# Latent attention on TensorE: values and ones as the stationary operand of the weighing, in two column halves

## The chip, the cores and the metric

One Trainium2 chip; the program runs on 8 of its cores, each on its own two of the 16 sequences, with no traffic between the cores. A core has TensorE (matrix multiply; PE in the profile), VectorE (DVE), ScalarE (ACT), GpSimd (POOL) and SyncE (SP). The metric is the device time in microseconds (us) of the slowest core.

## The reference

The model is a chain of four attention or scan layers, each followed by a feed-forward layer, over 16 sequences of 256 tokens of width 128. The change lies in the second attention, with 16 heads of 64:

```
h = layernorm(x) * ln_scale + ln_bias
c_q, c_kv = h @ w_down_q.T, h @ w_down_kv.T            # 64 wide
q, k, v = (c_q @ w_up_q.T, c_kv @ w_up_k.T, c_kv @ w_up_v.T), 16 heads of 64
q, k = rope(q), rope(k)
attn = softmax(q @ k.T / 8)                            # no mask, 256 x 256 a head
out = (attn @ v) @ w_out.T + residual
```

The result of `out` is added and normalised into the x that the next layer reads. All tensors are float32.

## The kernel before

A core holds two sequences (S = 2) of T = 256 tokens. `latent_attention` (L1126) builds one instruction program for each engine; their order is written out by hand, and engines wait for each other by semaphores only. The 16 heads of a sequence are worked on as 8 groups of two (NJ = 8, HPC = 2), so there are NG = 16 groups g, and the loop of each engine runs over STEPS = 19 steps c. In step c TensorE works on several groups at different stages:

- `project` (L1372) raises the latents of group c to q, k and their swapped copies for rope; VectorE multiplies them with the tables (`product`, L1555), GpSimd adds, ScalarE rounds (`high`), VectorE and GpSimd take the low parts (`q_low`, L1562).
- `maximum` (L1399, two a step) makes the scores of group c - 1 for one head at a time, query rows on the partitions, in bank 2; VectorE reduces them to the negated maximum (`maximum`, L1567). One bank serves both, so the next `maximum` of TensorE waits for the reduction before it. Every second step the maxima are turned (`turn_maxima`).
- `scores` (L1419) makes the scores of group c - 3 turned, keys on the partitions, in row halves of the array, one head in rows 0 to 63 and one in rows 64 to 127; ScalarE takes the exponential of each head into `pt` (`exp`, L1302), six buffers of [128 keys, 2 x 256].
- In every second step two groups are weighed (`weighed_at`, L1244), the groups c - 4 and c - 3. `weigh(g, u)` (L1438) handles one head: for each of two blocks of 128 queries the exponentials are stationary (128 keys x 128 queries) and the values move, 64 columns and a 65th of ones, so that the softmax's sum comes out as a 65th column. Both key blocks accumulate. A group is 8 matmuls, each of which is two records in the trace (fp32 goes in two passes). VectorE's `normalise(g)` (L1574) inverts the four sums of a row (128x4) and multiplies (128x256) into `o`, tokens on the partitions.
- `turn_heads` (L1453) transposes four blocks of `o` once for two groups into a bank, ScalarE copies them to `ot` (`turned`, L1315), and `output` (L1472) multiplies `ot` with `wout`. The first sequence's output stands in step 15 (OUT0), the second's behind the loop: for the pairs 0 and 1 before the last turning, for the pairs 2 and 3 behind it. Around the weighings of a step stand `turn_maxima` and the early projections of the next group, in the order weigh, turn, project, weigh, project.

In the steps before the last, the values of the second sequence are made in bank 3, which the turnings of the first sequence use too. Behind the last output matmul the tail (`Tail`, L66) takes statistics, normalises and turns x for the next layer. The first sequence's tail runs inside the loop, in steps 16 to 18: VectorE's statistics stand behind the normalisings of step 16.

Of the kernel before, what the change touches and what calls it, by code (L numbers as in the profile page):

```python
# [12 lines left out]
ALU = mybir.AluOpType  # L13
# [106 lines left out]
class Program:  # L120
# [1005 lines left out]
    def latent_attention(self, sb):  # L1126
# [17 lines left out]
        DV = DH + 1  # L1144
# [13 lines left out]
        va = sb("va", [P, KC, H, DV])  # L1158
# [26 lines left out]
        def late_gpsimd(pool):  # L1185
            split_up(pool, range(2, NUP))
            pool.memset(va[:, :, :, DH:DV], 1.0)
# [6 lines left out]
        def main():  # L1194
# [6 lines left out]
            ot, qk = chunks[:, 0:NJ, :], chunks[:, NJ:NJ + RT, :]  # L1201
# [11 lines left out]
            rec, o = sb("rec", [P, KC, HPC]), sb("o", [P, KC, H, DH])  # L1213
            bQK, bM, bMISC, bST, bPV, bPRE, bLAT = (0, 1), 2, 3, (4, 5), (6, 7), 4, (5, 6)

            bOT, bOUT = (3, 3, 3, 3, 0, 0, 2, 0), (3, 1)
# [11 lines left out]
            ot_ps, ot_kept, chain = sem("outT_ready"), sem("outT_kept"), sem("dve_chain")  # L1228
# [20 lines left out]
            def turned_at(c):  # L1249

                g = c - SCORE_LAG - 5
                return g // 2 if 0 <= g < NG - 2 and g % 2 == 0 else None

            LAST_TURNS = (NG // 2 - 2, NG // 2 - 1)
# [38 lines left out]
            def scalar(act, ahead):  # L1293
# [20 lines left out]

                def turned(w):  # L1315
                    i = w // (NJ // 2)
                    act.wait_ge(ot_ps, w + 1)
                    if i:
                        act.wait_ge(tail[0].y_ps, 1)
                    j = 2 * w % NJ  # L1320
                    act.activation(ot[:, j:j + 2, :], ps[bOT[w]][:].rearrange("p (j t) -> p j t", j=2),
                                   ACT.Copy).then_inc(ot_kept, 1)

                for c in range(STEPS):
# [15 lines left out]
                    for i, k, half in values_at(c):  # L1340
                        act.wait_ge(v_ps, values_before(i, k, half) + 1)
                        if i:
                            act.wait_ge(pv_done, (half + 1) * H // 2)
                        bank = bMISC if i else bPV[k]
                        act.activation(va[:, k, half * 8:(half + 1) * 8, 0:DH], ps[bank][:].rearrange("p (h d) -> p h d", d=DH),
                                       ACT.Copy).then_inc(v_kept, 1)
                    if turned_at(c) is not None:
                        turned(turned_at(c))
                    if c == LOW0:
                        tail[0].act(act)  # L1350
                turned(LAST_TURNS[0])
                ahead(act)
                turned(LAST_TURNS[1])
                tail[1].act(act)

            def tensor(pe, ahead):
                issued = {"values": 0, "turns": 0}
# [27 lines left out]
                def values(i, k, half):  # L1385
                    if i:
                        pe.wait_ge(v_kept, values_before(i, k, half))
                        pe.wait_ge(ot_kept, issued["turns"])
# [4 lines left out]
                    issued["values"] += 1  # L1393
# [44 lines left out]
                def weigh(g, u):  # L1438
                    i, h, n = g // NJ, 2 * (g % NJ) + u, 2 * g + u
                    pe.wait_ge(exp_done, n + 1)  # L1440
                    if u == 0:

                        pe.wait_ge(v_kept, values_before(i, KC - 1, h // 8 if i else 1) + 1)
                        if g >= 2:
                            pe.wait_ge(on_done, g - 1)
                    for t in range(KC):
                        out = ps[bPV[g % 2]][:, (t * HPC + u) * DV:(t * HPC + u + 1) * DV]
                        for k in range(KC):
                            m = nc.tensor.matmul(out, pt[:, n % NP, k * T + t * P:k * T + (t + 1) * P], va[:, k, h, :],  # L1449
                                                 start=(k == 0), stop=(k == KC - 1))  # L1450
                    m.then_inc(pv_done, 1)

                def turn_heads(w):  # L1453
                    i = w // (NJ // 2)
                    pe.wait_ge(on_done, 2 * w + 2)
                    if i == 0:
                        pe.wait_ge(v_kept, issued["values"])
# [994 lines left out]
```

## Time and profile before

| | us |
|---|---|
| median of 3 runs | 537.15 (536.3 to 537.74) |
| the profiled execution | 535.38 |
| its span, slowest core (core 6) | 533.6 |
| spans of the 8 cores | 530.6 to 533.6, granted clock 0.906 to 0.921 |

| engine | busy us | share of the span | instructions |
|---|---|---|---|
| PE, matmuls | 448.8 | 84% | 2310 |
| PEld, weight loads | 325.7 | 61% | 2310 |
| DVE | 402.3 | 75% | 775 |
| ACT | 239.6 | 45% | 418 |
| POOL | 211.8 | 40% | 197 |

The span runs from the first to the last instruction of a core. Busy shares are means over stages with different limits; the second attention lies between 103 and 219 us of the span.

### The profile page before, as it was taken

The page shows a single profiled execution, that of the slowest core. Times are in us where ns is not written, and L with a number is a line of the kernel's source. Part 1 is how long each engine was busy: PE and PEld are TensorE (multiplying, and loading weights), DVE is VectorE, ACT ScalarE, POOL GpSimd, SP SyncE. Part 2 cuts the span into 40 slices and gives each one's busy share as a digit, 9 for nine tenths or more (in the row PEclk, how much of TensorE's full clock was granted, in tenths as well). Part 3 has the DMA queues.
Part 4 walks back from the last instruction along what each step waited for, and adds up shares of the span by engine and source line. Part 5 has one row for each costly group of instructions (what it writes and reads, how often), then busy time and mean ns, then how long its engine had stood idle before and what let it go on. Part 6 is the DMA issues. An engine that isn't in the chain of part 4 may idle for free. (4 is left out here: it accounts for less than half of the span.)

```text
span 533.6 us, 6884 instructions; the slowest of 8 cores (530.6 to 533.6 us)
## 1 busy us (share of the span) xinstructions
PE 448.8 (84%) x2310; PEld 325.7 (61%) x2310; DVE 402.3 (75%) x775; ACT 239.6 (45%) x418; POOL 211.8 (40%) x197
## 2 busy tenths in 40 slices
PE   8978889878999999799999647887788797976774
PEld 6756556667988998577777312222466574754463
DVE  4796488667777642597887759999689999875695
ACT  2440645035344425377774385555066653240430
POOL 2872114325444324134553236777213463231131
PEclk8788699999999999799999857999989998995598
DMA  6820200130000000233400500000032200000000
GB/s 152 220 94 2 79 1 1 37 88 0 1 1 1 2 1 21 80 92 105 131 0 1 140 0 0 1 0 1 0 124 79 94 11 0 1 1 1 0 2 20
DMA packets 10875, 21.14 MB, mean 40 GB/s; under 512 B 3060, under 2 KB 5720, under 8 KB 10776
## 3 DMA queue, kind: packets, MB, share of 16 engines
q1 hardware_dynamic: 10376, 18.72, 11.9%
q0 software_dynamic: 320, 1.84, 1.5%
q8 instruction: 18, 0.29, 0.3%
q10 hardware_dynamic: 144, 0.15, 0.1%
q14 instruction: 17, 0.14, 0.1%
HBM read 20.44 MB, written 0.26 MB: 39 GB/s over the span
## 5 line engine op out<-in xcount | busy, mean ns | idle before, releaser
L1101 DVE TENSOR_TENSOR f_hl<-bank,f_hh 128x512 fp32r<-128x512 f32 x92 | 63.0, 689 | 3.1 <-ACT f_hh L847 0.6
L792 POOL TENSOR_TENSOR f_w_l<-f_w_in,f_w_h 128x1024 fp32r<-128x1024 f32 (+1 forms) x19 | 41.6, 2188 | 47.1 <-ACT f_w_h L818 47.1
L805 POOL TENSOR_TENSOR f_acc<-f_acc,f_tmp 128x512 f32<-128x512 f32 x20 | 25.8, 1288 | 68.2 <-DVE f_tmp L1053 68.2
L1092 DVE CAST f_hh<-bank 128x512 fp32r<-128x512 f32 x69 | 47.4, 687 | 6.9 <-PE bank L62 4.6
L211 PE MATMUL bank<-still 128*128 128x256 bf16 x370 | 49.0, 290 | 3.2 <-PEq L205 2.1
L1696 POOL TENSOR_TENSOR m_hc<-m_h,m_cs 128x512 f32<-128x512 f32 x32 | 40.6, 1269 | 24.6 <-DVE m_h L1854 24.6
L60 PE MATMUL bank<-f_hh,f_w_h 128*128 128x512 f32 x92 | 41.4, 449 | 8.3 <-DVE f_hl L1101 8.3
L1778 PE MATMUL bank<-m_hc,idF 128*128 128x512 f32 x64 | 37.1, 669 | 10.1 <-POOL m_hc L1696 10.0
L211 PEld LDWEIGHTS bank<-still 128*128 128x128 bf16 x370 | 38.0, 104 | 11.0 <-issue 3.6
L838 ACT ACTIVATE bank<-bank 128x512 f32<-128x512 f32 x52 | 30.3, 584 | 31.0 <-PE bank L62 30.9
L1281 POOL TENSOR_TENSOR a_up_in<-a_up_in 128x256 f32<-128x256 f32 x32 | 23.0, 729 | 49.2 <-DVE a_up_in L1560 49.0
L1854 DVE TENSOR_TENSOR_SCAN m_h<-bank,m_dbu 128x512 f32<-128x512 f32 x32 | 38.9, 1218 | 0.0
L62 PE MATMUL bank<-f_hl,f_w_h 128*128 128x512 f32 x92 | 37.0, 403 | 0.0
L61 PE MATMUL bank<-f_hh,f_w_l 128*128 128x512 f32 x92 | 36.7, 399 | 0.0
L838 ACT ACTIVATE bank<-bank,f_b 128x512 f32<-128x512 f32 x40 | 26.4, 659 | 15.9 <-PE bank L62 14.8
L1734 ACT ACTIVATE bank<-m_delta,m_a 128x510 f32<-128x510 f32 x32 | 22.1, 690 | 23.5 <-DVE m_h L1854 23.2
L1449 PE MATMUL bank<-a_va,a_pt 128*128 128x65 f32 x256 | 30.9, 275 | 0.0
L1449 PEld LDWEIGHTS bank<-a_va,a_pt 128*128 128x128 f32 x256 | 29.8, 192 | 0.9
L1306 ACT ACTIVATE a_pt<-bank 128x512 f32<-128x512 f32 x32 | 18.7, 595 | 24.9 <-PE bank L1434 24.9
L60 PEld LDWEIGHTS bank<-f_hh,f_w_h 128*128 128x128 f32 x92 | 17.6, 191 | 19.5 <-DVE f_hl L1101 11.6
L1778 PEld LDWEIGHTS bank<-m_hc,idF 128*128 128x128 f32 x64 | 10.0, 195 | 30.6 <-POOL m_hc L1696 30.2
L1571 DVE TENSOR_REDUCE a_negm<-bank 128x2 f32<-128x512 f32 x32 | 22.1, 690 | 6.7 <-PE bank L1408 6.3
(382 smaller groups left out, 1161.1 us busy)
## 6 DMA issues: line engine op xcount, KB each, us to landing
f_w_in<-in_f_w SPq DMA_DIRECT2D x19, 512.0 KB, 4.0
a_up_in<-in_a_up SPq DMA_DIRECT2D x5, 512.0 KB, 10.4
f_w_in<-in_f_w SPq DMA_DIRECT2D x8, 256.0 KB, 5.0
m_sel<-in_m_sel POOLq DMA_DIRECT2D x1, 1024.0 KB, 8.7
f_sel<-in_f_sel POOLq DMA_DIRECT2D x3, 256.0 KB, 8.1
f_w_in<-in_f_w SPq DMA_DIRECT2D x1, 576.0 KB, 3.6
a_cs<-in_a_cs SPq DMA_DIRECT2D x2, 256.0 KB, 8.2
a_wout<-in_a_wout SPq DMA_DIRECT2D x1, 512.0 KB, 11.8
```

The lines of the kernel that those rows point to most:

```text
L60: nc.tensor.matmul(out, wh, xh, start=start, stop=False)
L61: nc.tensor.matmul(out, wl, xh, start=False, stop=False)
L62: return nc.tensor.matmul(out, wh, xl, start=False, stop=stop)
L211: self.nc.tensor.matmul(bank[:, 0:T], self.still[:, 0:P], self.still[:], start=True, stop=True)
L792: pool.tensor_tensor(w_l[:, e % WR, :], w_in[:, e % RAW, :], w_h[:, e % WR, :].bitcast(F32), ALU.subtract).then_inc(w_low, 1)
L838: act.activation(hidden, hidden, act_fn, bias=b1[:, k:k + 1] if biases else 0.0).then_inc(h_act, 1)
L1092: v.tensor_copy(hh[:, k % HR, :], hidden).then_inc(h_high, 1)
L1101: v.tensor_tensor(hl[:, k % HR, :], hidden, hh[:, k % HR, :].bitcast(F32), ALU.subtract).then_inc(h_split, 1)
L1449: m = nc.tensor.matmul(out, pt[:, n % NP, k * T + t * P:k * T + (t + 1) * P], va[:, k, h, :], start=(k == 0), stop=(k == KC - 1))
L1696: pool.tensor_tensor(hc[:, q % RC, :], h[:, q % RH, :], cs[:, n % 2, :], ALU.mult).then_inc(hc_done, 1)
L1778: nc.tensor.matmul(ps[bY[k]][:], self.idF[:], hc[:, q % RC, :], start=(n == 0), stop=(n == NST - 1)).then_inc(sum_done, 1)
L1854: v.tensor_tensor_scan(h[:, q % RH, :], dA[q % RA], dbu[:, q % RD, :], 0.0, ALU.mult, ALU.add).then_inc(h_done, 1)
```

## The change

The operands of the weighing change places. For group g, each head's values of a key block (128 keys x 64) are now stationary, head 0 in the array's columns 0 to 63, head 1 in 64 to 127, and the exponentials move (256 queries). The result has the 2 x 64 head dimensions on the partitions and the queries in the columns: it is what `turn_heads` made. Four more matmuls with a stationary 128 x 64 tile of ones give the sums, each repeated over the 64 rows of its head, in the other half of the bank. The reciprocal is taken of that half and multiplied onto the first, straight into `ot`. `turn_heads`, ScalarE's `turned`, the column of ones in `va`, `o` and the semaphores between them are gone; the second sequence has its own `ot`. At the end six eighths of the second sequence's output are issued ahead of the last weighing, and the last two eighths behind it.

```diff
@@ tensor
-                def weigh(g, u):
-                    i, h, n = g // NJ, 2 * (g % NJ) + u, 2 * g + u
-                    pe.wait_ge(exp_done, n + 1)
-                    if u == 0:
-                        pe.wait_ge(v_kept, values_before(i, KC - 1, h // 8 if i else 1) + 1)
-                        if g >= 2:
-                            pe.wait_ge(on_done, g - 1)
-                    for t in range(KC):
-                        out = ps[bPV[g % 2]][:, (t * HPC + u) * DV:(t * HPC + u + 1) * DV]
-                        for k in range(KC):
-                            m = nc.tensor.matmul(out, pt[:, n % NP, k * T + t * P:k * T + (t + 1) * P], va[:, k, h, :],
-                                                 start=(k == 0), stop=(k == KC - 1))
+                def weigh(g):
+                    i, j, half = g // NJ, g % NJ, g % NJ // (NJ // 2)
+                    pe.wait_ge(exp_done, 2 * g + 2)
+                    pe.wait_ge(v_kept, values_before(i, KC - 1, half if i else 1) + 1)
+                    if g >= 2:
+                        pe.wait_ge(on_done, g - 1)
+                    for part in range(2):
+                        cols = slice(part * T, (part + 1) * T)
+                        for k in range(KC):
+                            for u, rows in enumerate(HEAD_ROWS):
+                                v_or_one = ones[:] if part else va[:, k, HPC * j + u, :]
+                                m = nc.tensor.matmul(ps[bPV[g % 2]][rows, cols], v_or_one, pt[:, (2 * g + u) % NP, k * T:(k + 1) * T],
+                                                     start=(k == 0), stop=(k == KC - 1))
                     m.then_inc(pv_done, 1)
-                def turn_heads(w):
...
@@ the last steps
                     if c == STEPS - 1:
                         tail[0].pe(pe)
-                        for w in (turned_at(c), LAST_TURNS[0]):
-                            turn_heads(w)
                     for n, y in enumerate(weighed_at(c)):
-                        for u in range(HPC):
-                            weigh(y, u)
+                        if y == NG - 1:
+                            ahead(pe)
+                            for t in range(KC):
+                                output(1, t, range(PAIRS - 1))
+                        weigh(y)
...
-                ahead(pe)
                 for t in range(KC):
-                    output(1, t, range(PAIRS - 2))
-                turn_heads(LAST_TURNS[1])
-                for w in (PAIRS - 2, PAIRS - 1):
-                    for t in range(KC):
-                        output(1, t, (w,))
+                    output(1, t, (PAIRS - 1,))
@@ scalar
-                        act.wait_ge(pv_done, n - NP + 1)
+                        act.wait_ge(pv_done, (n - NP) // 2 + 1)
@@ vector
                 def normalise(g):
                     i, j = divmod(g, NJ)
-                    dve.wait_ge(pv_done, 2 * g + 2)
-                    heads = ps[bPV[g % 2]][:, 0:KC * HPC * DV].rearrange("p (t u e) -> p t u e", t=KC, u=HPC)
+                    dve.wait_ge(pv_done, g + 1)
                     if g:
                         dve.wait_ge(on_done, g)
-                    v.reciprocal(rec[:], heads[:, :, :, DH]).then_inc(rec_done, 1)
+                    v.reciprocal(rec[:], ps[bPV[g % 2]][:, T:2 * T]).then_inc(rec_done, 1)
                     dve.wait_ge(rec_done, g + 1)
-                    if i:
-                        dve.wait_ge(ot_ps, j // 2 + 1)
-                    v.tensor_tensor(o[:, :, HPC * j:HPC * (j + 1), :], heads[:, :, :, 0:DH],
-                                    rec[:].unsqueeze(3).broadcast_to([P, KC, HPC, DH]), ALU.mult).then_inc(on_done, 1)
+                    v.tensor_tensor(ot[i][:, j, :], ps[bPV[g % 2]][:, 0:T], rec[:], ALU.mult).then_inc(on_done, 1)
```

## Rows read from the trace of the kernel before

**Rows 1.** Windows, two pairs of steps: us, PE, PEld, DVE, ACT, POOL busy, PEclk, DMA, GB/s
```profile
131.58:141.50 9.92, 9.78 (x87) 8.79 (x86) 7.42 (x15) 3.67 (x10) 4.60 (x7) 1.00 0.01 2
173.22:183.87 10.65, 10.52 (x94) 9.60 (x93) 7.51 (x15) 4.86 (x13) 4.62 (x7) 1.00 0.01 3
```

**Rows 2.** Groups by line and shape, second attention: busy us, mean ns, idle before
```profile
L1449 PE MATMUL bank<-a_va,a_pt 128*128 128x65 f32 x256 | 30.9, 275 | 0.0
...
L1468 PE MATMUL bank<-idF,a_o 128*128 128x128 f32 x32 | 4.6, 272 | 0.0
```

**Rows 3.** Timeline of VectorE over one pair: start us, duration us, instruction, idle before
```profile
143.54 0.18 DVE L1580 RECIPROCAL a_rec<-bank 128x4 f32<-128x4 f32 x1 [1.24 <-PE bank L1449]
143.76 0.42 DVE L1584 TENSOR_TENSOR a_o<-bank,a_rec 128x256 f32<-128x256 f32 x1
144.24 0.69 DVE L1560 TENSOR_TENSOR a_up_in<-bank,a_cs 128x512 f32<-128x512 f32 x1
145.97 0.18 DVE L1580 RECIPROCAL a_rec<-bank 128x4 f32<-128x4 f32 x1 [1.04 <-PE bank L1449]
146.18 0.42 DVE L1584 TENSOR_TENSOR a_o<-bank,a_rec 128x256 f32<-128x256 f32 x1
146.53 0.68 DVE L1560 TENSOR_TENSOR a_up_in<-bank,a_cs 128x512 f32<-128x512 f32 x1
147.12 0.68 DVE L1571 TENSOR_REDUCE a_negm<-bank 128x2 f32<-128x512 f32 x1
...
148.39 0.69 DVE L1571 TENSOR_REDUCE a_negm<-bank 128x2 f32<-128x512 f32 x1
149.53 1.29 DVE L1560 TENSOR_TENSOR a_up_in<-bank,a_cs 128x512 f32<-128x512 f32 x2 [0.44 <-PE bank L1382]
150.74 0.68 DVE L1571 TENSOR_REDUCE a_negm<-bank 128x2 f32<-128x512 f32 x1
...
152.01 0.69 DVE L1571 TENSOR_REDUCE a_negm<-bank 128x2 f32<-128x512 f32 x1
153.94 0.18 DVE L1580 RECIPROCAL a_rec<-bank 128x4 f32<-128x4 f32 x1 [1.24 <-PE bank L1449]
```

**Rows 4.** Groups by line and shape of VectorE, whole span: its other reciprocals
```profile
L592 DVE RECIPROCAL a_rec<-a_den 128x16 f32<-128x16 f32 x4 | 1.0, 250 | 0.1
L2097 DVE RECIPROCAL f_rscale<-f_scale 128x44 f32<-128x44 f32 x2 | 0.9, 428 | 0.1
...
L2025 DVE RECIPROCAL a_rec<-bank 128x32 f32<-128x32 f32 x2 | 0.7, 351 | 0.2 <-PE bank L1981 0.2
```

**Rows 5.** Timeline of TensorE: fp32 matmuls moving 256 columns, and matmuls in row halves
```profile
19.83 3.40 PE L471 MATMUL bank<-a_prod,idF 128*128 128x256 f32 x15
...
204.05 0.30 PE L1434 MATMUL bank<-a_QH,a_KL 64*128 64x256 f32 x2
204.17 0.30 PE L1434 MATMUL bank<-a_QL,a_KH 64*128 64x256 f32 x2
```

**Rows 6.** Timeline of the stage's end, VectorE and TensorE
```profile
198.85 0.18 DVE L1580 RECIPROCAL a_rec<-bank 128x4 f32<-128x4 f32 x1 [1.24 <-PE bank L1449]
...
201.02 0.42 DVE L1584 TENSOR_TENSOR a_o<-bank,a_rec 128x256 f32<-128x256 f32 x1
...
203.16 0.73 DVE L96 TENSOR_SCALAR X<-bank,a_meanvar,a_rstd 128x128 f32<-128x128 f32 x2 [0.82 <-POOL a_rstd L107]
...
204.76 0.44 PE L116 MATMUL bank<-idF,X 128*128 128x128 f32 x2
...
205.91 3.68 PE L1449 MATMUL bank<-a_va,a_pt 128*128 128x65 f32 x32
...
212.14 2.01 PE L1482 MATMUL bank<-a_wout,a_up_in 128*128 128x128 f32 x16
```

**Rows 7.** Windows, a stretch behind the start of the stage, columns as in rows 1
```profile
118.00:121.00 3.00, 3.00 (x14) 2.60 (x12) 1.43 (x3) 1.20 (x2) 0.11 (x1) 0.63 0.00 0
```

**Rows 8.** Timeline of TensorE at the start of the stage
```profile
103.44 4.96 PE L211 MATMUL bank<-still 128*128 128x256 bf16 x44 [2.07 <-PEq L205]
```

More of the change, by code:

```diff
@@ L1143, in latent_attention @@
         LO_ROWS = (HIGH, LOW)
-        DV = DH + 1
         NG = S * NJ
@@ L1186, in late_gpsimd @@
             split_up(pool, range(2, NUP))
-            pool.memset(va[:, :, :, DH:DV], 1.0)
+            pool.memset(ones[:], 1.0)
             pool.memset(negm[:], 0.0)
@@ L1342, in scalar @@
                         if i:
-                            act.wait_ge(pv_done, (half + 1) * H // 2)
+                            act.wait_ge(pv_done, (half + 1) * NJ // 2)
                         bank = bMISC if i else bPV[k]
-                        act.activation(va[:, k, half * 8:(half + 1) * 8, 0:DH], ps[bank][:].rearrange("p (h d) -> p h d", d=DH),
+                        act.activation(va[:, k, half * 8:(half + 1) * 8, :], ps[bank][:].rearrange("p (h d) -> p h d", d=DH),
                                        ACT.Copy).then_inc(v_kept, 1)
-                    if turned_at(c) is not None:
-                        turned(turned_at(c))
                     if c == LOW0:
                         tail[0].act(act)
-                turned(LAST_TURNS[0])
                 ahead(act)
-                turned(LAST_TURNS[1])
                 tail[1].act(act)
             def tensor(pe, ahead):
-                issued = {"values": 0, "turns": 0}
                 self.keep_running(ps[bMISC], 44)
@@ L1451, in weigh @@
                     m.then_inc(pv_done, 1)
-                def turn_heads(w):
[L1454 to L1457, printed above, removed]
-                    elif w == LAST_TURNS[0]:
-                        pe.wait_ge(nm_kept, S * NBATCH)
-                    else:
-                        pe.wait_ge(rt_done, 2 * NG)
-                    if bOT[w] in bOT[:w]:
-                        pe.wait_ge(ot_kept, max(n for n in range(w) if bOT[n] == bOT[w]) + 1)
-                    issued["turns"] += 1
-                    for e in range(2):
-                        j = 2 * w % NJ + e
-                        for t in range(KC):
-                            m = nc.tensor.transpose(ps[bOT[w]][:, e * T + t * P:e * T + (t + 1) * P],
-                                                    o[:, t, 2 * j:2 * j + 2, :].rearrange("p h d -> p (h d)"), self.idF[:])
-                    m.then_inc(ot_ps, 1)
@@ L1472, in output @@
                 def output(i, t, pairs):
                     for w in pairs:
-                        pe.wait_ge(ot_kept, i * NJ // 2 + w + 1)
-                        if i == 0 and t == 0 and w == 0:
-                            pe.wait_ge(v_kept, S * 2 * KC)
-                            pe.wait_ge(ot_kept, PAIRS)
+                        pe.wait_ge(on_done, i * NJ + 2 * w + 2)
                         if t == 0 and w == 0:
+                            if i == 0:
+                                pe.wait_ge(v_kept, S * 2 * KC)
+                            else:
+                                pe.wait_ge(rt_done, 2 * NG)
@@ L1514, in tensor @@
                         values(i, k, half)
-                    if turned_at(c) is not None and c < STEPS - 1:
-                        turn_heads(turned_at(c))
                     if c == OUT0:
```

27 lines of the change are left out of this document (6 added, 21 removed).

## The prediction

> **What bounds the kernel now.** I read the windows view of the second attention first, then its groups by line, then one pair of steps instruction by instruction on VectorE and on TensorE. Heads are weighed in pairs of steps, so the stage repeats itself once per pair. One pair takes 9.92 us early and 10.65 us later [rows 1]; the reader sees there that TensorE is busy 98 to 99% of the pair and VectorE 7.4 to 7.5 us of it, at a full granted clock. In the groups, `weigh` issues 256 matmul records, 16 for each of 16 head groups, and the turning of the blends issues 32 [rows 2]. On VectorE, in the pair that runs from 143.54 to 153.94 us (10.40 us), the reader sees two real waits, 1.24 us before the first reciprocal and 1.04 us before the second, both for the weighing matmuls; everywhere else VectorE either works or stands in a short exchange with TensorE over the maxima [rows 3]. So TensorE sets the pace and VectorE has little over: of the 2.28 us of waits only the 1.04 us can be filled. Ahead of the first one both engines leave the same exchange together: TensorE has just issued the step's last maximum and goes on to weigh for 1.84 us, VectorE reduces that maximum in 0.69 us and then has nothing else.
>
> **The change, part by part.** *The reciprocal.* Before, VectorE inverts 4 sums per partition in 0.18 us [rows 3]. After, each sum stands in 64 rows and 256 columns, so one reciprocal covers 128x256. The trace has no reciprocal that long, but it has others: 16 elements 250 ns, 32 elements (from PSUM) 351 ns, 44 elements 428 ns [rows 4]. That is (428 - 250) / 28 = 6.4 ns an element, and from 4 to 44 elements (428 - 183) / 40 = 6.1 ns. Extended to 256: 428 + 212 x 6.4 = 1.78 us, or 428 + 212 x 6.1 = 1.73 us; I take 1.75 us. The lower bound is what a 128x256 multiply costs, 0.42 us [rows 3]; it would need the per-element price to break off. The upper bound is 2.1 us, if long reciprocals cost a fifth more per element than the short ones. Each of the 16 reciprocals thus grows by 1.75 - 0.18 = 1.57 us. The multiply behind it stays 128x256 from PSUM, 0.42 us.
> The Trainium skill ("VectorE: DVE Perf Modes", section "First, the fixed hardware budget") says that the reciprocal is an iterative divide with a repeat count of 8. An estimate by that count at the engine's 0.96 GHz (same skill, its first page, "Trainium Kernel Development and Optimization", section "NeuronCore Architecture") would be 256 x 8.3 ns = 2.1 us, and the total would come out about 5 us higher. Measured slope and rule agree that the cost is per element; the measured 6.1 to 6.4 ns decides.
>
> *What of it is covered.* In a pair VectorE's order is fixed: first normalise, a rope product, second normalise, a rope product, maximum, low part, maximum. The first reciprocal's 1.57 us fills the 1.04 us wait before the second and runs 0.53 us beyond it. The second's 1.57 us has no wait behind it: the next maximum follows at once at 147.12 [rows 3], and its matmul was issued long before. So a pair grows by 2 x 1.57 - 1.04 = 2.10 us. Behind it stands TensorE: its second maximum of the odd step waits for VectorE's first one, and the following projections, scores and weighing are queued behind that. TensorE then idles some 2 us a pair, in one block.
>
> *The turned blends go.* Eight turnings of four transposes, 0.54 us on TensorE each in the loop (32 records of 0.27 us, spaced 0.12 to 0.14) [rows 2], and eight ScalarE copies of 128x512. In pairs from the third on they are why a pair takes 10.65 instead of 10.40 us [rows 1, 3]. With VectorE the bound, what they give back is that 0.26 us a pair and no more: 2.10 - 0.26 = 1.84 us. ScalarE is not near the bound, so its copies and their waits are worth nothing inside the loop.
>
> *The weighing itself.* Before: 16 records a head group, 8 matmuls of two fp32 passes, about 0.115 us apart, 1.84 us [rows 2, 3]: with 65 columns moving, that is the pace of loading 128 columns. After: again 8 matmuls and 16 records, each moving 256 columns through 64 stationary ones. An fp32 record of 128x256 takes (3.40 - 0.38) / 14 = 0.216 us [rows 5]. If the two column halves work at once, 8 x 0.216 = 1.73 us; if one after the other, 16 x 0.216 = 3.45 us. The trace has no column halves, but it has row halves: two records of the two halves start together, and the next two follow after 0.12 us [rows 5], so pairing is complete there. I take that, with 0.2 us for entering and leaving the other shape: 1.9 us, 0.1 us more than now, and only the first of a pair lies on the chain: 8 x 0.1 = 0.8 us.
> The Trainium skill ("TensorE: Matmul & The Clock Gate", section "Measured speedup vs the span model") gives 2.38 times for three column tiles. An estimate from that share for two tiles, 1.6 times, makes a weighing 2.2 us, some 4 us more in all.
>
> *The waits.* `weigh` now waits for both exponentials of its group at once. Before the first weighing of a pair the maximum and its exchange take longer than the two exponentials, and by the second they are 2 us old. On TensorE only projections are queued behind; I price it at nothing to 0.3 us a pair and take nothing. ScalarE's wait for freed exponential buffers is by group instead of head; six buffers are three groups, so nothing. Memsets and the changed buffers cost nothing.
>
> *The sum.* There are eight weighing pairs (256 records, 32 a pair) [rows 2], so seven intervals between them. Two intervals without a turning: 2 x 2.10 = 4.2 us. Three with one: 3 x 1.84 = 5.5 us. The sixth interval holds the first sequence's output; its second maximum is 1.84 us late and the output waits behind it: 1.84 us. Then the seventh and the end, in the clock of the old trace. Normalising the seventh pair: reciprocal at 198.85, multiply 1.79 us later, 0.40 to the next reciprocal, multiply at 202.83 instead of 201.02. From there to the finished x of the first sequence it is 2.87 us (201.02 to 203.89) [rows 6], so 205.70; TensorE waits for it, where it now turns x at 204.76. Against that the eight transposes behind it (0.88 us) are gone, and the last pair starts at 206.05 instead of 205.91 [rows 6]. Weighing to 207.9, residual and 24 output records (0.49 + 24 x 0.119 = 3.35 us) to 211.25, last weighing to 213.1, reciprocal and multiply 0.1 + 1.79 + 0.47 to 215.45, last 8 output records 1.1 us to 216.55. Now the output ends at 214.15 [rows 6]. So 2.4 us more: what was hidden before the last output, a 0.6 us normalise, is now 2.3 us with nothing beside it. Total: 4.2 + 5.5 + 1.84 + 2.4 + 0.8 = 14.8 us. The profiled execution took 535.4 us with a span of 533.6; it lies 1.8 us under the median of 537.15. By the sum it becomes 550.2, and the median **552**.
>
> **The rivals.** *The column halves don't overlap.* The first weighing of a pair takes 3.45 instead of 1.84 us; the second, with 0.7 us of turning and projection before it, then ends 4.2 us after the first, against 2.8 us of VectorE work: 1.6 + 1.4 = 3.0 us a pair, 24 us over eight, 576 us. For it: no row shows column halves in fp32, and each needs its own moving stream, where row halves share one. Against it: the row halves. Partly overlapping gives 555 to 566.
> *The clock falls.* TensorE idles about 2 us a pair. After the broken start of this stage the granted clock was 0.63 of full between 118 and 121 us, so at 1.2 GHz for most of it [rows 7]; against it, the 2.07 us of idling before 103.44 was followed by 44 records in 4.96 us, 0.11 us each, the same pace as elsewhere at full clock [rows 8]. If after each block TensorE ran at 1.2 GHz for some microseconds, the maximum (0.4 us) and the first four projection records (0.5 us) would double on the chain and about 0.6 us of the longer scores behind them would show, an estimate of 1.5 us a pair; over seven pairs 10 us: 562.
> *The other side: the reciprocal is cheap and TensorE stays the bound.* If the long reciprocal cost like any 128x256 operation, 0.42 us, the 1.04 us wait would swallow most, and the turnings would come off TensorE: four of 0.54 us in the loop and its sixth interval, 0.54 and 0.88 us near the end, 0.4 us at the last one, together -3.9 us: 533. It decides below about 0.7 us a reciprocal, where what one adds is no more than the 0.54 us that a turning gives. Against it stand three lengths on one line.
>
> **How the numbers follow.** Chances: forecast as worked out (548 to 557 us) 0.62; clock falls 0.15; halves overlap partly or not 0.15; cheap reciprocal 0.05; something in between, about no change, 0.03. A measurement of this kernel can tell 0.3% from no change; the forecast is 2.8% slower. Range 545 to 566: the lower end is the lines' price less 0.4 us a reciprocal, the upper takes in the clock case and partial overlap, and leaves out full serialisation and the gain. Faster 0.05, same 0.03, slower 0.92.
>
> **What would show it.** Right: reciprocals of 128x256 at about 1.75 us, 28 us in all; pairs of 12 to 12.5 us; no wait before the second reciprocal of a pair, 1.2 to 1.4 us before the first; TensorE idle about 2 us a pair until a maximum of VectorE; weighing of about 1.9 us. Wrong: a reciprocal well under 1 us, weighing groups of 3.5 us, or the granted clock of the loop under 0.95.

## Result: 3.5% slower, 554.87 us against 536.72 us

Four runs of each: the changed kernel took 554.87 us (554.07 to 555.89), the kernel before 536.72 (533.52 to 537.74); the ratio is 1.035, 95% interval 1.0301 to 1.0398. The forecast was 552, from 545 to 566. The profiled execution has spans of 545.9 to 553.6 us (before 530.6 to 533.6) at granted clocks of 0.893 to 0.907. In some executions of every kernel here the cores of one half of the chip run at a lower granted clock and the time is longer; the medians below hold such executions, the ratios leave the longer ones out.

All of it is in the second attention. I measure this stage from VectorE's `a_C` at its start to the statistics `f_st` of the next layer. Before, it takes 107.2 to 107.5 us on every core; after, 125.6 to 127.5 on seven cores and 121.0 on core 3. What lies behind `f_st` takes 312 to 316 us in both. The difference of core 3 from the others is the first thing to read. Windows of the changed kernel, each from the first reciprocal of a pair of steps to that of the next, on two cores (columns are in the first line):

```profile
core 3: us, PE busy (x) PEld busy (x) DVE busy (x) ACT busy (x) POOL busy (x), PEclk, DMA share, GB/s
135.36:147.13 11.77, 10.15 (x87) 7.44 (x88) 10.39 (x15) 3.88 (x9) 4.63 (x6) 1.00 0.01 1
147.13:159.35 12.22, 10.61 (x89) 7.80 (x90) 10.41 (x14) 4.48 (x10) 4.62 (x6) 1.00 0.01 1
171.59:184.67 13.08, 11.60 (x89) 8.85 (x90) 10.37 (x14) 4.48 (x10) 4.66 (x6) 0.87 0.00 1
...
core 7: us, PE busy (x) PEld busy (x) DVE busy (x) ACT busy (x) POOL busy (x), PEclk, DMA share, GB/s
135.61:148.41 12.80, 11.32 (x87) 8.63 (x88) 10.38 (x15) 3.88 (x9) 4.65 (x6) 0.87 0.01 1
148.41:161.49 13.08, 11.60 (x89) 8.91 (x90) 10.38 (x15) 4.49 (x10) 4.67 (x6) 0.87 0.00 1
174.55:186.77 12.22, 10.59 (x89) 7.80 (x90) 10.40 (x14) 4.48 (x10) 4.62 (x6) 1.00 0.00 1
```

Beside [rows 1]: VectorE is busy 10.4 us a pair instead of 7.4 to 7.5, and TensorE, which filled 98 to 99% of a pair, now stands idle 1.6 us of 12.22. Where the granted clock stays at 1.00 a pair takes 11.77 or 12.22 to 12.24 us; where the window's mean is 0.87 it takes 0.9 to 1.3 us more (12.63 to 12.82 and 13.06 to 13.52 us), and in the last two of the seven intervals 1.6 us more. Seven cores have this in four to six of their seven intervals, core 3 in one. The groups of the stage on core 7 (busy us, mean ns, idle before):

```profile
L1532 DVE RECIPROCAL a_rec<-bank 128x256 f32<-128x256 f32 x16 | 28.1, 1754 | 15.5 <-PE bank L1426 15.4
L1426 PE MATMUL bank<-a_pt,a_va 128*64 128x256 f32 x128 | 18.3, 408 | 0.0
L1426 PE MATMUL bank<-a_pt,a_ones 128*64 128x256 f32 x128 | 17.4, 395 | 0.0
L1385 PE MATMUL bank<-a_KH,a_QH 64*128 64x256 f32 x64 | 17.3, 353 | 11.7 <-DVE a_negm L1524 10.8 <-ACT a_KH L1306 0.8
```

The sixteen reciprocals cost 28.1 us, and TensorE's `maximum` now waits 10.8 us for VectorE. VectorE's timeline of core 3's pair at full clock, to be laid beside [rows 3]:

```profile
147.13 1.76 DVE L1532 RECIPROCAL a_rec<-bank 128x256 f32<-128x256 f32 x1 [1.19 <-PE bank L1426]
148.92 0.42 DVE L1534 TENSOR_TENSOR a_up_in<-bank,a_rec 128x256 f32<-128x256 f32 x1
149.26 0.68 DVE L1513 TENSOR_TENSOR a_up_in<-bank,a_cs 128x512 f32<-128x512 f32 x1
149.86 1.75 DVE L1532 RECIPROCAL a_rec<-bank 128x256 f32<-128x256 f32 x1
...
152.59 0.68 DVE L1524 TENSOR_REDUCE a_negm<-bank 128x2 f32<-128x512 f32 x1
...
157.47 0.69 DVE L1524 TENSOR_REDUCE a_negm<-bank 128x2 f32<-128x512 f32 x1
159.35 1.76 DVE L1532 RECIPROCAL a_rec<-bank 128x256 f32<-128x256 f32 x1 [1.20 <-PE bank L1426]
```

First to second reciprocal: 2.73 us (before 2.43). Second reciprocal to maximum: 2.73 (before 1.15). Maximum to the next pair: 6.76 (before 6.82). So 10.40 + 0.30 + 1.58 - 0.06 = 12.22. The wait of VectorE before the second reciprocal is gone, the 1.2 us before the first is still there.

### The profile page after: what moved, and what is told of

Its sections match the earlier page's. It is cut to its first block and busy times, and to the rows that moved or that the text cites. A ratio compares the mean times of both kernels' runs of the same rounds, so it can differ in the third digit from the quotient of the medians.

```text
span 553.6 us, 6789 instructions; the slowest of 8 cores (545.9 to 553.6 us)
## 1 busy us (share of the span) xinstructions
PE 453.2 (82%) x2278; PEld 312.8 (56%) x2278; DVE 428.4 (77%) x775; ACT 235.8 (43%) x410; POOL 211.3 (38%) x197
## 3 DMA queue, kind: packets, MB, share of 16 engines
q1 hardware_dynamic: 10376, 18.72, 11.4%
q0 software_dynamic: 320, 1.84, 1.4%
## 5 line engine op out<-in xcount | busy, mean ns | idle before, releaser
L211 PE MATMUL bank<-still 128*128 128x256 bf16 x370 | 51.2, 299 | 3.1 <-PEq L205 2.0
L1274 POOL TENSOR_TENSOR a_up_in<-a_up_in 128x256 f32<-128x256 f32 x32 | 23.1, 729 | 65.4 <-DVE a_up_in L1513 64.8
L211 PEld LDWEIGHTS bank<-still 128*128 128x128 bf16 x370 | 39.4, 108 | 11.9 <-issue 3.2
L1727 PE MATMUL bank<-m_hc,idF 128*128 128x512 f32 x64 | 38.5, 698 | 8.6 <-POOL m_hc L1645 8.5
L1532 DVE RECIPROCAL a_rec<-bank 128x256 f32<-128x256 f32 x16 | 28.1, 1754 | 15.5 <-PE bank L1426 15.4
L1513 DVE TENSOR_TENSOR a_up_in<-bank,a_cs 128x512 f32<-128x512 f32 x32 | 21.5, 685 | 8.4 <-PE bank L1361 8.3
## 6 DMA issues: line engine op xcount, KB each, us to landing
m_sel<-in_m_sel POOLq DMA_DIRECT2D x1, 1024.0 KB, 10.4
```

What stands on the lines that cost most here:

```text
L211: self.nc.tensor.matmul(bank[:, 0:T], self.still[:, 0:P], self.still[:], start=True, stop=True)
L1532: v.reciprocal(rec[:], ps[bPV[g % 2]][:, T:2 * T]).then_inc(rec_done, 1)
L1727: nc.tensor.matmul(ps[bY[k]][:], self.idF[:], hc[:, q % RC, :], start=(n == 0), stop=(n == NST - 1)).then_inc(sum_done, 1)
```

## The experiments

**How long must the reciprocal be?** Two kernels shorten it, in the new form of the weighing.

```diff
+                v.memset(rec[:], 1.0)            # once
-                v.reciprocal(rec[:], ps[bPV[g % 2]][:, T:2 * T]).then_inc(rec_done, 1)
+                v.reciprocal(rec[:, 0:4], ps[bPV[g % 2]][:, T:T + 4]).then_inc(rec_done, 1)     # short96: 96 columns
```

> The kernel after, with the reciprocal cut to 4 of its 256 columns (the other reciprocals are 1, so this part of the softmax's division is left out). My theory: the long reciprocal is the whole loss. Then VectorE has its slack back, TensorE is the bound, the turned blends are really gone, and the time falls to about 533 us, 4 us under the kernel before: pairs of 9.9 to 10.1 us. Rival: the new form of the weighing or its waits cost something too; then it stays above 540 us.

> The kernel after, with the reciprocal over 96 of the 256 columns (the others are 1; that part of the division is left out). By the measured 6.2 ns an element it takes 0.76 us, just above the 0.7 us from which I said it decides. My theory: a pair grows by 2 x 0.58 less what fills the wait before the second reciprocal (0.58), and loses the 0.54 us of turning: level with the kernel before, 535 to 539 us. Rival (the cost has a step somewhere and not a slope): either as short as with 4 columns or as long as with 256.

Measured: short4 541.09 us (10 runs; before 537.65, 13 runs), ratio 1.0036 (0.9986 to 1.0086), level (the interval holds 1) and not the gain of 3.9 us; short96 543.71, ratio 1.0134 (1.0043 to 1.0226). One window of each, columns as above, short4 first:

```profile
151.13:161.89 10.76, 10.60 (x89) 7.80 (x90) 7.54 (x14) 4.26 (x10) 4.61 (x6) 1.00 0.01 2
```

```profile
155.15:166.38 11.23, 10.62 (x89) 7.82 (x90) 8.50 (x15) 4.31 (x10) 4.62 (x6) 1.00 0.00 0
```

With the reciprocal back at 0.18 us the pair is 10.76 us, TensorE full again (10.60 of 10.76), not the 10.1 that the removed turnings should leave of 10.65. VectorE's timeline of the pair before shows why:

```profile
141.21 0.69 DVE L1514 TENSOR_TENSOR a_up_in<-bank,a_cs 128x512 f32<-128x512 f32 x1 [0.19 <-PE bank L1361]
143.10 0.18 DVE L1533 RECIPROCAL a_rec<-bank 128x4 f32<-128x4 f32 x1 [1.20 <-PE bank L1426]
143.32 0.42 DVE L1535 TENSOR_TENSOR a_up_in<-bank,a_rec 128x256 f32<-128x256 f32 x1
```

Its first reciprocal was at 140.38, so the two weighings end 2.72 us apart, where it was 2.43 with the old form [rows 3]. TensorE's timeline, the kernel before (core 6) above and short4 (core 1) below, shows where this comes from:

```profile
175.05 0.39 PE L1416 MATMUL bank<-idF,a_negm 128*128 128x128 f32 x2
175.75 1.89 PE L1449 MATMUL bank<-a_va,a_pt 128*128 128x65 f32 x16
177.45 0.36 PE L1381 MATMUL bank<-a_C,a_UH 128*128 128x256 f32 x1
...
140.26 0.44 PE L1393 MATMUL bank<-idF,a_negm 128*128 128x128 f32 x2
141.11 1.08 PE L1426 MATMUL bank<-a_pt,a_va 128*64 128x256 f32 x8
142.99 0.39 PE L1360 MATMUL bank<-a_C,a_UH 128*128 128x256 f32 x1
```

From its first record to what follows, the second weighing of a pair takes 1.88 us where it took 1.70, and the turned maxima and the projection ahead of it, whose matmuls are the same, take 0.85 instead of 0.70: together the 0.3 us. The first weighing takes 1.88 instead of 1.83 us.

This explains short96 too: the first reciprocal of a pair is hidden within those 2.72 us at any length up to 1.75 us, the second is not. From 0.18 to 0.76 us the pair grew by 0.47, from 0.76 to 1.75 by 1.00. By these lengths, an estimate, what one reciprocal adds begins near 0.3 us and goes on as a slope. On seven cores the stage takes 108.1 to 108.4 us in short4 and 111.9 to 112.1 in short96, against 107.2 to 107.5 before.

**Is the reciprocal enough by itself?** The kernel before, with nothing but a long reciprocal added.

```diff
+                    v.reciprocal(pad_rec[:], ps[bPV[g % 2]][:, 0:T])
                     v.reciprocal(rec[:], heads[:, :, :, DH]).then_inc(rec_done, 1)
```

> The kernel before, with one more reciprocal of 128x256 out of the blends' bank into a scratch tile ahead of each small one. Nothing else changes. My theory: the reciprocal alone, in the old form of the weighing, costs 2 x 1.79 - 1.04 - 0.26 = 2.3 us a pair, about 2 us behind the loop's last weighings, and 3 to 4 us for the clock that falls in TensorE's idle blocks: 553 to 558 us, no better than the kernel after. Rival (the loss is the new form): under 545 us.

Measured: 565.31 us (5 runs), ratio 1.0535 (1.0407 to 1.0663): a loss without the change, and more than the 553 to 558 us expected. Group and windows of core 2:

```profile
L1581 DVE RECIPROCAL a_pad_rec<-bank 128x256 f32<-128x256 f32 x16 | 28.1, 1754 | 13.7 <-PE bank L1450 13.5
...
144.06:157.27 13.21, 11.23 (x91) 10.32 (x89) 10.45 (x17) 4.49 (x10) 4.67 (x6) 0.87 0.00 1
170.45:182.80 12.35, 10.70 (x95) 9.62 (x93) 10.48 (x16) 5.09 (x11) 4.61 (x6) 1.00 0.00 1
```

A pair at full clock is 12.35 us, close to the changed kernel's 12.22, and one in which the clock fell is again 0.9 us longer; on six cores the first pair took 15.1 us, at a granted clock of 0.70 (core 4). The stage takes 127 to 132 us. So the reciprocal alone brings both parts of the loss, the longer pair and the clock. The time compares less well: of the 10 us by which the slowest core lies above the changed kernel's, 5 are in the stage and 9 behind it, while its stage begins 4.5 us earlier; the part behind the stage, some 320 us on two cores, is not explained.

**What does the clock cost?** TensorE at the idle block, core 7 and then core 3 of the changed kernel, each record with its start:

```profile
141.80 0.67 PE L1385 MATMUL bank<-a_KH,a_QH 64*128 64x256 f32 x2 [1.48 <-DVE a_negm L1524]
142.40 0.58 PE L1360 MATMUL bank<-a_C,a_UH 128*128 128x256 f32 x1
142.78 0.41 PE L1361 MATMUL bank<-a_C,a_UL 128*128 128x256 f32 x1
...
141.55 0.50 PE L1385 MATMUL bank<-a_KH,a_QH 64*128 64x256 f32 x2 [1.48 <-DVE a_negm L1524]
142.21 0.28 PE L1361 MATMUL bank<-a_C,a_UL 128*128 128x256 f32 x1
142.32 0.28 PE L1360 MATMUL bank<-a_C,a_UH 128*128 128x256 f32 x1
```

Both cores waited the same 1.48 us. On core 7 the records behind it stand 0.21 us apart until 145.2, on core 3 0.12 us: 1.2 GHz for some 3.4 us on the one, 2.4 GHz on the other. To see the whole price, ten of the kernel's idle-time matmuls were put into the block.

```diff
@@ tensor, between scores and the second maximum of odd steps
+                    if 0 <= x < NG and c % 2 and c > SCORE_LAG + 1:
+                        pe.wait_ge(v_kept, ...)
+                        self.keep_running(ps[bMISC], 10)
                     if 0 <= x < NG:
                         maximum(x, 1)
```

> The kernel after, with 10 matmuls of zeros (128x256, bf16, 1.15 us at full clock) in TensorE's idle block of every odd step from 5 to 15, where it waits for VectorE's first maximum. Theory: of the pairs' 12.2 to 13.5 us some 0.8 us each is the granted clock falling in that block; with the filler it stays up, pairs come to 11.8 to 12.5 us and the time falls by 3 to 5 us against the kernel after, to 550 to 552 us. Rival: the clock's loss lies beside VectorE's work and costs nothing: no change from 555 us, or a little more where the filler delays the second maximum.

Measured: 550.45 us (4 runs), ratio 1.0265 (1.0169 to 1.0361), the stage 119.8 us on two cores and 120.1 to 123.7 on the others. A window of core 4:

```profile
142.84:155.07 12.23, 11.81 (x99) 8.69 (x100) 10.41 (x14) 4.48 (x10) 4.62 (x6) 1.00 0.00 1
```

On all eight cores the first interval takes 11.8 us, the next four 12.2 and the sixth 14.5: where the ten matmuls stand, the clock is kept. The seventh interval has none, and on five cores it takes 10.8 to 11.4 instead of 9.4 us. So of the changed kernel's loss of some 20 us in the stage (core 7), 12 are the reciprocal and its exposed end, and 7 are the clock that falls while TensorE waits for it. By the ratios of the two kernels the ten matmuls win 0.85% of 536, some 4.6 us, with intervals that overlap.

**Do the two column halves work at once?** First the order alone, then both heads in one half.

```diff
-                        for k in range(KC):
-                            for u, rows in enumerate(HEAD_ROWS):
+                        for u, rows in enumerate(HEAD_ROWS):
+                            for k in range(KC):
-                                m = nc.tensor.matmul(ps[bPV[g % 2]][rows, cols], ...      # same_half only
+                                m = nc.tensor.matmul(ps[bPV[g % 2]][LOW, cols], ...
```

> The kernel after, with the order of the eight matmuls of a weighing changed: both key blocks of one column half first, then both of the other, so that neighbours in the queue go to the same half. If the halves overlap only between neighbours, a weighing grows from 1.9 to about 3 us; the first of a pair is on the chain, the second in part: 1.1 + 0.5 us a pair, some 12 us in all, 567 us. If TensorE reaches past the busy half for the other, or if the halves do not overlap at all, the time stays at 555 us.

> The changed kernel with the order of halves_apart, and both heads' results written to rows 0 to 63, so that every matmul of the weighing uses the same column half of the array (head 1's results overwrite head 0's; the second half of each sum and blend is not computed). In the changed kernel 16 records of 128x256 fp32 with 64 stationary columns take 1.88 us, in halves_apart as well. Theory A (the pace comes from the two halves working at once): with one half in use the 16 records follow each other at the 0.216 us of a full fp32 record, 3.45 us a weighing; the pair grows by about 1.6 us on the chain and the second weighing ends later too, some 3 us a pair, 24 us over the stage: 575 to 582. Theory B (a record with 64 stationary columns takes 0.115 us by itself): weighing stays 1.9 us, time stays 553 to 557.

Measured: halves_apart 555.66 us (4 runs), ratio 1.0372 (1.0307 to 1.0437), as the changed kernel; same_half two runs, 581.38 and 590.33 us, without a ratio. TensorE's first weighing and a later window in same_half, core 2:

```profile
133.50 1.94 PE L1426 MATMUL bank<-a_pt,a_va 128*64 128x256 f32 x8
135.28 1.89 PE L1426 MATMUL bank<-a_pt,a_ones 128*64 128x256 f32 x8
137.10 0.44 PE L1393 MATMUL bank<-idF,a_negm 128*128 128x128 f32 x2
...
152.40:168.06 15.66, 14.07 (x89) 9.91 (x90) 10.51 (x14) 4.48 (x10) 4.62 (x6) 1.00 0.01 1
```

A weighing takes 3.60 us from its first record to what follows, the pair 15.66 us, 3.4 more than the changed kernel's 12.22. Theory A holds: 581.38 us lies at the upper edge of its 575 to 582, and its 3.0 us a pair were too few. The halves do overlap in the changed kernel, 1.88 instead of 3.60 us, and whether a half's four records stand in a row or alternate with the other's makes 0.1 us a pair at most (12.31 against 12.23 us at full clock).

**Without VectorE's reciprocal.** ScalarE was busy 4.5 us of the changed kernel's 12.2 us pair. Here it takes the logarithm of the sums and the exponential of its negative, and VectorE only multiplies, for the second group of a pair after the next step's second maximum.

```diff
@@ scalar
+                    act.activation(lg[:], ps[bPV[g % 2]][:, T:2 * T], ACT.Ln).then_inc(lg_done, 1)
...
+                    act.activation(rec[:, g % 2, :], lg[:], ACT.Exp, scale=-1.0).then_inc(rec_done, 1)
@@ vector
-                    v.reciprocal(rec[:], ps[bPV[g % 2]][:, T:2 * T]).then_inc(rec_done, 1)
```

> The kernel after, with the reciprocals taken off VectorE: ScalarE takes the logarithm of the sums and the exponential of its negative (128x256 each, about 0.4 us), with a table set that holds both functions, and VectorE only multiplies; the second multiply of a pair stands behind the next step's second maximum. Nothing is left out. Theory: VectorE keeps its slack, TensorE is the bound without the turned blends: pairs of 10.0 to 10.3 us, 532 to 536 us, a little under the kernel before. Rival: ScalarE's queue (it waits for a weighing before it may go on to the next exponentials) takes the bound: over 540 us.

Measured: 545.77 us (4 runs), ratio 1.0181 (1.0123 to 1.0238): 9 us better than the changed kernel and worse than expected (532 to 536). A window of core 5:

```profile
160.47:171.23 10.76, 10.61 (x92) 7.81 (x90) 6.99 (x12) 5.75 (x14) 4.63 (x6) 1.00 0.01 2
```

The pair is 10.76 us, of which TensorE is busy 10.61, so ScalarE's queue does not hold it: the same pair as in short4 by another way, and what the new form costs where TensorE sets the pace. The stage takes 110.6 to 112.6 us. The other part of the loss lies ahead of it: this kernel's table loads were written by hand, each behind its wait. ScalarE's first one starts at 4.79 us, where it is 1.18 in the kernel before, and the stage begins at 111.6 to 116.3 us instead of 109.7 to 113.7. The next kernel makes the sums in half the records (the exponentials are now written in the rounded format that these one-pass matmuls read).

```diff
-                    for part in range(2):
...
+                    for k in range(KC):
+                        for u in range(HPC):
+                            nc.tensor.matmul(ps[bPV[g % 2]][:, T:2 * T], ones[:, u, :], pt_r[:, (2 * g + u) % NP, k * T:(k + 1) * T],
+                                             start=(k == 0 and u == 0), stop=(k == KC - 1 and u == HPC - 1))
```

> by_logs (inverse by ScalarE's logarithm and exponential, nothing left out) with the sums in four instead of eight records: the exponentials are written in the rounded fp32r format, and the sums are four full-array one-pass matmuls a group whose stationary 128x128 holds ones in the columns of one head and zeros in the other's; the values are weighed as before from the same bits. In by_logs the pair is 10.77 us, TensorE the bound, the eight records of ones take 0.91 to 1.03 us. Theory A (TensorE sets the pace of this form): four records at 0.12 us save 0.44 us a weighing, 0.9 us a pair, seven intervals and the end about 7 us: 537 to 541, level with the kernel before within 1%. Theory B (something else, ScalarE with 1.6 us more a pair or the exchange of maxima, is close behind): pairs stay above 10.4 us and the time stays 543 to 546.

Measured: 541.83 us (5 runs), ratio 1.0115 (1.0045 to 1.0185). Core 4:

```profile
167.88:178.05 10.17, 10.01 (x84) 7.66 (x82) 6.99 (x12) 5.75 (x14) 4.64 (x6) 1.00 0.01 2
```

The pair is 10.17 us, shorter than the 10.65 of before, and the stage 107.0 to 107.6 us on six cores. So theory A holds for the pairs, with 0.6 instead of 0.9 us a pair; the time lies between the two theories and is still 1.2% above the kernel before.

**The end of the stage.** In the changed kernel, core 3, the last reciprocal stands alone:

```profile
221.25 2.84 PE L1441 MATMUL bank<-a_wout,a_ot 128*128 128x128 f32 x24
...
226.02 1.76 DVE L1532 RECIPROCAL a_rec<-bank 128x256 f32<-128x256 f32 x1 [2.97 <-PE bank L1426]
...
228.29 1.16 PE L1441 MATMUL bank<-a_wout,a_ot 128*128 128x128 f32 x8 [2.32 <-DVE a_ot L1534]
```

TensorE waits 2.32 us for its multiply. The 24 output records ahead of the last weighing could stand beside it instead. Both of the next kernels move them; logs_weigh_first also issues each load of ScalarE's function table ahead of the wait in front of it.

```diff
                     for n, y in enumerate(weighed_at(c)):
-                        if y == NG - 1:
-                            ahead(pe)
-                            for t in range(KC):
-                                output(1, t, range(PAIRS - 1))
                         weigh(y)
@@ behind the loop
+                ahead(pe)
+                for t in range(KC):
+                    output(1, t, range(PAIRS - 1))
```

> The changed kernel with one thing moved: the last weighing (group 15) stands ahead of the 24 output records of the second sequence instead of behind them. It tests the prediction's end term, 2.4 us, of which 2.3 us were a reciprocal and a multiply with nothing beside them. Theory A (that exposure is real): the last normalise now lies beside the 24 records (2.84 us), TensorE's wait of 2.3 us before the last 8 records goes, the stage becomes about 2.3 us shorter, 552 to 553. Theory B (VectorE or the exponentials of the last group hold the end in either order): the wait moves in front of the 24 records, which need group 13's multiply, and nothing is won, 554 to 556.

> logs_one_pass with the last weighing ahead of the 24 output records, and with each of the 14 loads of ScalarE's function table issued ahead of the wait in front of it; in logs_one_pass each stood behind that wait, where the kernel before starts its first at 1.18 us and logs_one_pass at 4.40. Nothing of the computation is left out. The stage of logs_one_pass lasts 107.1 us on the cores whose clock held, against 107.5 before. Expected: stage 105.0 to 105.5 (the last logarithm, exponential and multiply, 1.9 us with the wait, now beside the outputs), the start 1 to 2 us earlier, and the time 2 to 3 us under the kernel before, ratio 0.995, at least level. If instead the later start was chance and the end is held by ScalarE, it stays at 538 to 542.

Measured: weigh_first has a ratio of 1.0301 (1.0265 to 1.0337) and a stage of 118.2 us on its two best cores, 2.8 under the 121.0 of core 3, each with one pair at the lower clock; the wait is gone:

```profile
218.23 1.03 PE L1426 MATMUL bank<-a_pt,a_va 128*64 128x256 f32 x8
219.09 1.03 PE L1426 MATMUL bank<-a_pt,a_ones 128*64 128x256 f32 x8
220.59 3.73 PE L1441 MATMUL bank<-a_wout,a_ot 128*128 128x128 f32 x32
```

logs_weigh_first took 534.05 us (12 runs; before 537.26, 17 runs), ratio 0.9958 (0.9939 to 0.9977): 0.4% under the kernel before, the first of these kernels to be so. Its first table load is back at 1.19 us and its stage begins at 107.3 to 110.8 us. But the stage took 105.7 to 107.2 us where 105.0 to 105.5 were expected, and what it gained on logs_one_pass lies ahead of the first multiply (23.1 to 25.0 us into the stage, before 25.7 to 30.3). Its end became longer: from the seventh pair's first multiply to `f_st` it takes 19.1 to 19.8 us, in logs_one_pass 18.2. GpSimd's weight work in logs_one_pass (core 4), then the end of logs_weigh_first (core 5):

```profile
208.60 4.66 POOL L725 TENSOR_TENSOR f_w_l<-f_w_in,f_w_h 128x1024 fp32r<-128x1024 f32 x2 [5.25 <-ACT f_w_h L39]
...
204.35 4.65 POOL L737 TENSOR_TENSOR f_w_l<-f_w_in,f_w_h 128x1024 fp32r<-128x1024 f32 x2 [6.93 <-ACT f_w_h L51]
207.21 2.07 DVE L259 TENSOR_SCALAR a_var<-a_meanvar 128x2 f32<-128x2 f32 x1
209.94 0.72 POOL L134 TENSOR_TENSOR a_rstd<-a_var,mhalf 128x2 f32<-128x2 f32 x1
```

Both of the last logarithms now stood ahead of the next layer's weight work on ScalarE, and so GpSimd began its part of it later, after 6.93 us of idling instead of 5.25, and held up the variance's root. The variance itself, 0.17 us elsewhere, took 2.07 us and ended 0.3 us after GpSimd's long instructions; why is not shown. The last kernel turns the logarithms and the weight work round.

```diff
@@ scalar, the last step
+                    if c == STEPS - 1:
+                        ahead(act)
                     for y in weighed_at(c):
                         invert(y)
```

> logs_weigh_first with one thing moved on ScalarE: the next layer's weight rounding (2.7 us, and behind it 4.65 us of GpSimd) stands ahead of the last two logarithms instead of behind them; nothing is left out. In logs_weigh_first the stage took 106.5 us where 105.0 to 105.5 were expected, and the trace shows GpSimd in that weight work until 209.0 while the layer's last a_rstd (GpSimd, 0.72 us) waits for it to 209.94; without that wait it would start at about 207.7. Theory A (GpSimd's queue is the new wait): the stage becomes 104.3 to 104.8 us and the time about 2 us shorter, 531.5 to 532.5, ratio 0.991 to 0.993. Theory B (the last inverses, now 2.7 us later, take the place of that wait, since the last 8 output records need them at about 205.4): nothing is won, 533.5 to 535.

> The same kernel as logs_ahead_first, timed again beside the kernel before, since there one half of the chip's cores ran the later layers at a lower granted clock (about 320 us behind the second attention instead of 313) in every execution and no ratio came of it. On its undisturbed cores the stage took 103.0 us and the spans were 522 to 526.5. Theory A (the lower clock was that chip's state and not the kernel's): all cores at 523 to 530 us, time 530 to 532, ratio 0.989 to 0.994. Theory B (the kernel's denser TensorE work brings the lower clock about): again half of the cores near 534 us, time 536 to 538, no gain.

Measured: the first time no ratio came of it (538.27 us in the median, before 535.55). The second time it took 535.78 us (13 runs; before 537.40, 17 runs), ratio 0.9933 (0.9893 to 0.9973), 0.7% under the kernel before. The stage was 102.9 to 104.2 us, on all cores the first time and on seven of eight the second, where 104.3 to 104.8 were expected, and from the seventh pair's first multiply to `f_st` it takes 16.7 us: theory A of GpSimd's queue holds. The variance's root follows at once:

```profile
202.68 4.68 POOL L737 TENSOR_TENSOR f_w_l<-f_w_in,f_w_h 128x1024 fp32r<-128x1024 f32 x2 [3.32 <-ACT f_w_h L51]
...
209.14 0.17 DVE L259 TENSOR_SCALAR a_var<-a_meanvar 128x2 f32<-128x2 f32 x1
209.46 0.72 POOL L134 TENSOR_TENSOR a_rstd<-a_var,mhalf 128x2 f32<-128x2 f32 x1 [1.12 <-DVE a_var L259]
```

Of the two theories about the later layers' clock neither is shown: six of the 13 executions took 529.85 to 532.81 us, the other seven 535.8 to 555.3; of the 17 of the kernel before, twelve took 534.8 to 537.9 us and five 540.3 to 559.5.

## Why the prediction held, step by step

- *The reciprocal, 1.75 us.* 1754 ns. The line through 16, 32 and 44 elements carried to 256, six times as far. The Trainium skill's repeat count ("VectorE: DVE Perf Modes", section "First, the fixed hardware budget") led to an estimate of 2.1 us; this case's trace agrees that the cost is per element, but gives 1754 / 256 = 6.9 ns with the fixed part and some 6.2 without it, under the 8.3 of the estimate.
- *What of it is covered, 1.04 us: mis-sized.* Taken at full clock, a pair without a turning grew by 1.82 us and not by 2.10 (plus 0.1 for the weighing), one with a turning by 1.58 and not 1.84. The second reciprocal's 1.57 came as priced (1.58). The first one's overhang was 0.30 and not 0.53: multiply to product is 0.34 us where 0.48 was taken from a VectorE that stood idle for 0.06 between them, product to the next instruction 0.60 where the product's duration of 0.69 was taken. [Rows 3] had both spacings behind the second multiply: 0.35 and 0.59. To the seventh pair's first reciprocal core 3 needed 76.1 us; with the intervals of before it is 65.2, so +10.8, of which 0.85 is its one pair at the lower clock: +10.0, where the sum had 4.2 + 5.5 + 1.84 = 11.5 and most of 0.8.
- *The weighing, 1.9 us.* 1.88 us from first record to what follows. By the share that the Trainium skill gives for three column tiles ("TensorE: Matmul & The Clock Gate", section "Measured speedup vs the span model") the estimate was 2.2 us; two halves measured here are at 1.88, 1.9 times as fast as in one half. That the total would rise by some 4 us with it does not follow from the sum's own rule, by which only the first weighing counts: 8 x 0.3 = 2.4 us. The rival that they don't overlap was priced at 3.0 us a pair; same_half shows 3.4, since both weighings of a pair show in full. What no step had is the 0.3 us more from one weighing's end to the next one's (short4): the old second weighing took 1.70 us and not 1.84, and what stands between the two takes 0.15 us more. In the changed kernel these 2.72 us of TensorE lie beside 2.73 us of VectorE and cost nothing.
- *The end, 2.4 us.* From the seventh pair's first reciprocal to `f_st` 23.0 us on core 3 and 20.35 before: 2.7. Its cause, a last normalise with nothing beside it, is shown by weigh_first, which takes all of it back.
- *The clock: the step that failed.* It was a rival with a chance of 0.15 at 1.5 us a pair, and the forecast put it at nothing. The rows leaned on a 2.07 us wait that was followed by full speed [rows 8]; core 3 shows such waits too, and core 7, after the same 1.48 us, the fall. It came in four to six of the seven intervals of seven cores, at 0.9 to 1.3 us each and 1.6 in the last two; filled takes it away. So forecast and rival were both part of the truth: about 13 us of bare chain, 2 less than the 14.8 of the sum, and 5 to 7 us of clock. The two misses have opposite signs: that the total came within 3 us of 552 is luck.
- *The other side, 533 us below 0.7 us a reciprocal: wrong in both numbers.* With the reciprocal at 0.18 us the time is level. The rival took each turning at the 0.54 us that it keeps TensorE busy, though [rows 1, 3] had its worth at 0.26 a pair, and it left the new shape at 0.1. Short4's pair of 10.75 against the 10.40 and 10.65 of before [rows 1, 3] gives +0.35 a pair for the shape and -0.25 for the turning: nothing is left to win. What a reciprocal adds begins near 0.3 us (the estimate above), not at 0.7.
- *The waits, nothing.* The pairs at full clock leave no room for one.
- *What would show it.* Pairs "of 12 to 12.5": 11.8 to 12.2 at full clock, 12.6 to 13.5 below it. TensorE idle "about 2 us": 1.6. "The granted clock of the loop under 0.95" was named as a sign of being wrong, and it was there: 0.87 in most pairs.

## What to carry to other kernels

An operand that is spread over rows so that it can be applied in one multiply makes every operation on it as long as its widest axis: with a per-element reciprocal that axis is the price, and it should be taken on an engine that is free, as here, or before the spreading, which no run here tried. Price a removed piece of work by what ends last when it is gone, not by its own length. And when the bounding engine begins to wait for another, reckon with its clock as a second cost; a chain worked out in durations of full clock leaves it out. Moving work on a helper engine's queue is moving whatever waits behind it two engines on, as GpSimd's weight work showed.

## What the runs showed of the hardware

- The same wait of TensorE (1.48 us, at the same place of the program) is followed by 1.2 GHz on one core and by 2.4 GHz on another. The lower clock cost 0.9 to 1.6 us a pair, and ten matmuls in the gap held it at 1.00 in every pair that had them, on all eight cores.
- A 128x256 fp32 reciprocal costs 1754 ns on VectorE, a multiply of the same size 420. A logarithm and an exponential of that size on ScalarE take 0.38 and 0.42 us, so an inverse is cheaper there by 0.95 us, and runs beside VectorE's work.
- Fp32 matmuls with 64 stationary columns in two column halves overlap (16 records in 1.88 us, 3.60 in one half), with four of a half in a row or alternating. Between two such weighings a group of full-array matmuls takes 0.85 us, between two full-array ones 0.70.
- A table load of ScalarE is 1.28 us. With 14 of them behind their waits the stage begins at 111.0 to 116.3 us (by_logs, logs_one_pass), with the same 14 ahead of them at 107.3 to 110.8 (logs_weigh_first), and in the kernel before at 109.7 to 113.7.
